# Layer 2's third weight in seven quarter products per pair of tiles, with new orders, weight loads and residual loads, in a four-layer graph network kernel

## The chip, the cores and the metric

The kernel runs on one core of one Trainium2 chip. The metric is the device time of one execution in microseconds (us), as the median of several runs. The core's engines are named as the profile names them: PE is TensorE (its weight loads are PEld), DVE is VectorE, ACT is ScalarE, POOL is GpSimd and SP is SyncE. Each runs its own list of instructions, and they wait for each other by semaphores.

## The reference

There are 128 graphs of 64 nodes with 512 features each, and a 64x64 adjacency matrix per graph. Four graph layers run one after the other, each on relu(layernorm(x)), with a residual sum. The layer that the change is about is the third (number 2):

```
# --- layer 2 ---
h = jnp.maximum(_layernorm(x, axis=-1), 0.0)
x = x + _L2_gnn_ref(h, adj, L2_gnn_Wv, L2_gnn_bv, L2_gnn_aw, L2_gnn_ab, L2_gnn_Wk, L2_gnn_bk)

def _L2_gnn_ref(X, A, Wv, bv, aw, ab, Wk, bk):
    Xw = X @ Wv + bv
    sj = Xw @ aw[:d, 0]
    si = Xw @ aw[d:, 0]
    e = jax.nn.leaky_relu(sj[:, None, :] + si[:, :, None] + ab[0], negative_slope=0.2)
    alpha_matrix = A * jnp.exp(e)
    transition = alpha_matrix / (jnp.sum(alpha_matrix, axis=-1, keepdims=True) + 1e-12)
    H = jnp.zeros(...)
    Xk = X
    for k in range(Wk.shape[0]):          # three weights of 512x512
        H = H + Xk @ Wk[k] + bk[k]
        Xk = jnp.einsum('bij,bjd->bid', transition, Xk)
    return jax.nn.relu(H)
```

Layer 0 is a hypergraph convolution with two weights (512 to 1024 to 512) and a layer norm between them, layer 1 a graph convolution with three weights, layer 3 a mean over neighbours and one weight of 1024 to 512.

## The kernel before, in words

Two graphs are stacked to a tile of 128 rows; 64 tiles in 16 groups of four (t = 0 to 3), two pairs (u = 0 and 1) in a group. A layer runs over all groups before the next begins; x goes to memory and back between layers. Within a layer, each engine's program is a loop over groups whose body follows a table written by hand, such as `order_seven` (layer 0 from its third group on) or `order_diffuse` (layer 2). An entry is a step and a tile or pair, and each engine issues its part of that step when it comes to the entry: ("p6", 0) on PE is a product, on ACT and DVE what copies or sums it. A step with `_n` belongs to the next group, so that groups overlap. The last group of a layer has a table of its own (`last_diffuse` between layers 2 and 3). Some engines' orders are the same table with their own exceptions.

Matmuls run in two parts of each operand, a high and a low one (`_hi`, `_lo`). `product` is three matmuls (L704, L705, L706): high by high, high by low, low by high. ACT makes the high part by a copy (L1006), DVE or POOL the low part by a difference (L1338, L1738).

Seven products instead of eight per pair. For a product of two tiles with two weights, layers 0, 2 and 3 take the pair as a 2x2 block matrix and form it from seven block products (steps p1 to p7) of sums that DVE builds of the input's blocks (`sums`, `s5`) and of the weights' blocks (T1 to T4, L1606). c11, c12, c21 and c22 are DVE's sums of the products. In layer 2 that holds for Wk[1] and Wk[2] together. Its third weight, Wk[0] (W0), is taken by `lin0`: ACT copies the bias into the accumulator (`seed`), and `linear` adds four blocks of 128 rows by 512 columns for each tile:

```
def linear(bank, t, place, start=True, stop=True, **checks):
    for k in range(KB):
        last = product(ps[:, t, bank, :], col_hi[:, t, k * P:(k + 1) * P], col_lo[:, t, k * P:(k + 1) * P],
                       w_hi[:, place, k, :], w_lo[:, place, k, :], ...)
```

Then `adj1` and `adj0` apply the transition matrix (made by DVE and ACT from scores: `sj`, `alpha`, `tt`), and ACT takes the relu (`adj0`, L1003).

Weights for layers 2 and 3 are loaded by ACT's queue in batches (`BATCHES`, `load0` to `load6`) into a few buffers and split into their parts one by one (`stage`, steps numbered 0 to 31), at places in the tables that `STAGING` lists. Layer 3's weights take the room of layer 2's in its last group, as soon as PE has used them there.

SP issues the transfers of a group in this order: the next group's x, the adjacency (L645), in layers 2 and 3 the four tiles of the residual (L656), then the stores of this group's result (L661). The adjacency load waits in layer 0 for the last reader of the buffer, in layer 2 for the scaling of the edge weights (L1565). In layer 0 DVE's step `hprep` reads the adjacency of the next group (L1369, incidence matrix).

Of the kernel before, what the change touches and what calls it, by code (L numbers as in the profile page):

```python
# [25 lines left out]
P = 128  # L26
# [13 lines left out]
def order_hyper():  # L40
    return [
        ("lin1", 0), ("mid", 0), ("adj0", 3), ("lin1", 1), ("mid", 1), ("adj0hi", 3), ("midnorm", 0),
        ("midnorm", 1), ("resid", 0), ("lin1", 2), ("resid", 1), ("tra", 0), ("seedb", 0), ("lin1", 3), ("mid", 2),
        ("tra", 1), ("mid", 3), ("resid", 2), ("seedb", 1), ("midnorm", 2), ("trb", 0), ("lina", 0),
        ("hprep_n", 0), ("lina", 1), ("stats_n", 0), ("hprep_n", 1), ("midnorm", 3), ("tra", 2), ("hprep_n", 2),
        ("trb", 1), ("tra", 3), ("seedb", 2), ("hprep_n", 3), ("resid", 3), ("seedb", 3), ("linb", 0),
        ("binc_n", 0), ("binc_n", 1), ("trb", 2), ("binc_n", 2), ("lina", 2), ("stats_n", 1), ("stats_n", 2),
        ("linb", 1), ("lina", 3), ("stats_n", 3), ("adjb", 0), ("trb", 3), ("norm_n", 0), ("norm_n", 1),
        ("hyp_n", 0), ("binc_n", 3), ("norm_n", 2), ("linb", 2), ("split_n", 0), ("adjb", 1), ("hyp_n", 1),
        ("split_n", 1), ("linb", 3), ("split_n", 2), ("adjb", 2), ("hyp_n", 2), ("adj0_n", 0), ("adj0hi_n", 0),  # L50
        ("adjb", 3), ("hyp_n", 3), ("adj0hi_n", 1), ("deg_n", 0), ("adj0_n", 1), ("adj0_n", 2), ("adj0hi_n", 2),
        ("norm_n", 3), ("deg_n", 1), ("split_n", 3),
    ]
# [37 lines left out]


# [110 lines left out]
RAW = 4  # L203
# [1807 lines left out]
```

## Time and profile before

| | |
|---|---|
| median of 3 runs | 2592.27 us (2591.56 to 2592.81) |
| the profiled execution, its time and span | 2591.5 us |
| runs' median over that span | 0.8 us |
| PE busy | 2554.0 us, 12770 matmuls |
| PE's weight loads | 2138.6 us, beside the matmuls |
| DVE, ACT, POOL busy | 1796.6, 1494.4, 1637.7 us |
| mean granted clock of PE | 0.998 |

Busy time of an engine is the time in which an instruction is in it. PE's matmuls overlap: one is listed with some 0.39 us and the next starts 0.23 us later, so that what a row of matmuls costs is read from start to start, not from the mean length. The granted clock is a share of 2.4 GHz. The page gives the profiled execution's own time as its span; what lies around the span is not on it, and the runs' median is 0.8 us above it.

### The profile page before, as it was taken

The page shows a single profiled execution, that of the slowest core. Times are in us where ns is not written, and L with a number is a line of the kernel's source. Part 1 is how long each engine was busy: PE and PEld are TensorE (multiplying, and loading weights), DVE is VectorE, ACT ScalarE, POOL GpSimd, SP SyncE. Part 2 cuts the span into 40 slices and gives each one's busy share as a digit, 9 for nine tenths or more (in the row PEclk, how much of TensorE's full clock was granted, in tenths as well). Part 3 has the DMA queues.
Part 4 walks back from the last instruction along what each step waited for, and adds up shares of the span by engine and source line. Part 5 has one row for each costly group of instructions (what it writes and reads, how often), then busy time and mean ns, then how long its engine had stood idle before and what let it go on. Part 6 is the DMA issues. An engine that isn't in the chain of part 4 may idle for free.

```text
span 2591.5 us, 45988 instructions
## 1 busy us (share of the span) xinstructions
PE 2554.0 (99%) x12770; PEld 2138.6 (83%) x12770; DVE 1796.6 (69%) x4137; ACT 1494.4 (58%) x2775; POOL 1637.7 (63%) x2532
## 2 busy tenths in 40 slices
PE   7999999999999999999999999999999999999999
PEld 6878888888888888888888888888888887788887
DVE  7777777777777676666566667666776766677776
ACT  5555555555555664544444546665656656666665
POOL 7686666666666663333333336777677677877776
PEclk9999999999999999999999999999999999999999
DMA  4111111111111321111111122222222223444443
GB/s 135 55 60 46 42 38 42 45 39 43 42 43 48 112 68 53 51 53 51 49 51 53 47 80 77 76 87 91 78 98 77 90 86 108 139 137 146 158 136 119
DMA packets 146546, 197.41 MB, mean 76 GB/s; under 512 B 55603, under 2 KB 55603, under 8 KB 146486
## 3 DMA queue, kind: packets, MB, share of 16 engines
q1 hardware_dynamic: 138560, 183.55, 21.9%
q10 hardware_dynamic: 7926, 13.13, 1.6%
q8 instruction: 28, 0.46, 0.1%
q14 instruction: 32, 0.26, 0.0%
HBM read 129.52 MB, written 67.11 MB: 76 GB/s over the span
## 4 chain that ended last, share of the span: by engine, by line
PE 87%; DVE 5%; issue 3%; POOL 2%; DMA 2%; ACT 1%; SPq 1%; DVEq 0%; ACTq 0%; POOLq 0%
PE ps L704 25%; PE ps L706 24%; PE ps L705 24%; PE ps L721 6%; PE ps L746 4%; PE ps L724 2%; DVE stats L1464 1%; DMA adj_in<-adj_t 1%; DVE wide L1359 1%; POOL w_lo L1738 1%; DVE wide L1416 0%; SPq L645 0%; DMA x_res<-out 0%; POOL x_res L1881 0%; POOL row_lo L1738 0%
## 5 line engine op out<-in xcount | busy, mean ns | idle before, releaser
L704 PE MATMUL ps<-w_hi,col_hi 128*128 128x512 f32 x2152 | 858.1, 399 | 4.0 <-DVE w_lo L1338 1.5
L706 PE MATMUL ps<-w_hi,col_lo 128*128 128x512 f32 x2152 | 842.2, 391 | 0.0
L705 PE MATMUL ps<-w_lo,col_hi 128*128 128x512 f32 x2152 | 840.4, 391 | 0.0
L706 PEld LDWEIGHTS ps<-w_hi,col_lo 128*128 128x128 f32 x2152 | 404.8, 188 | 87.9
L704 PEld LDWEIGHTS ps<-w_hi,col_hi 128*128 128x128 f32 x2152 | 405.2, 188 | 82.5 <-issue 3.8
L705 PEld LDWEIGHTS ps<-w_lo,col_hi 128*128 128x128 f32 x2152 | 405.9, 189 | 77.4
L1006 ACT ACTIVATE col_hi<-ps 128x512 fp32r<-128x512 f32 x456 | 258.9, 577 | 177.3 <-PE ps L724 89.8
L1767 POOL TENSOR_TENSOR var_eps<-moments,eps_ln 128x1 f32<-128x1 f32 x256 | 52.6, 205 | 422.1 <-DVE moments L1355 422.0
L704 PE MATMUL ps<-w_hi 128*128 128x512 f32 x736 | 300.5, 408 | 12.3 <-DVE wide L1359 5.5
L706 PE MATMUL ps<-w_hi,w_lo 128*128 128x512 f32 x736 | 288.7, 392 | 0.0
L705 PE MATMUL ps<-w_lo,w_hi 128*128 128x512 f32 x736 | 287.7, 391 | 0.0
L1738 POOL TENSOR_TENSOR row_lo<-normed,row_hi 128x512 fp32r<-128x512 f32 x160 | 207.5, 1297 | 95.5 <-ACT row_hi L1006 94.7
L721 PE MATMUL ps<-adj_both,row_hi 128*128 128x256 f32 x1024 | 247.4, 329 | 0.9 <-DVE deg L1399 0.8
L724 PE MATMUL ps<-adj_both,row_lo 128*128 128x128 f32 x1024 | 228.4, 223 | 0.0
L1338 DVE TENSOR_TENSOR col_lo<-ps,col_hi 128x512 fp32r<-128x512 f32 (+1 forms) x256 | 163.4, 648 | 68.3 <-ACT col_hi L1006 68.2
L721 PEld LDWEIGHTS ps<-adj_both,row_hi 128*128 128x128 f32 x1024 | 193.9, 189 | 10.0 <-issue 3.2
L724 PEld LDWEIGHTS ps<-adj_both,row_lo 128*128 128x128 f32 x1024 | 196.8, 192 | 5.6
L1006 ACT ACTIVATE wide<-ps 128x512 f32<-128x512 f32 (+1 forms) x248 | 133.5, 539 | 109.6 <-PE ps L706 50.8
L1003 ACT ACTIVATE row_hi<-ps 128x512 fp32r<-128x512 f32 x128 | 76.5, 597 | 204.6 <-PE ps L706 204.5
L1342 DVE TENSOR_TENSOR wide<-ps,col_hi 128x512 f32<-128x512 f32 x200 | 137.1, 686 | 76.4 <-ACT col_hi L1006 75.1
L1352 DVE BATCH_NORM_STATS2 stats<-x_in 128x6 f32<-128x512 f32 x256 | 174.9, 683 | 21.6 <-DMA x_in<-out 19.7
L704 PEld LDWEIGHTS ps<-w_hi 128*128 128x128 f32 x736 | 138.7, 188 | 49.7 <-DVE wide L1359 11.1
(191 smaller groups left out, 5223.9 us busy)
## 6 DMA issues: line engine op xcount, KB each, us to landing
out<-x_res SPq DMA_DIRECT2D x256, 256.0 KB, 2.0
x_in<-out SPq DMA_DIRECT2D x192, 256.0 KB, 2.8
x_res<-out SPq DMA_DIRECT2D x128, 256.0 KB, 3.2
x_in<-x SPq DMA_DIRECT2D x64, 256.0 KB, 2.6
adj_in<-adj_t SPq DMA_DIRECT2D x96, 64.0 KB, 2.4
raw<-wk ACTq DMA_DIRECT2D x14, 256.0 KB, 3.6
raw<-w ACTq DMA_DIRECT2D x12, 256.0 KB, 2.7
raw<-w_t ACTq DMA_DIRECT2D x10, 256.0 KB, 3.9
```

The lines of the kernel that those rows point to most:

```text
L704: nc.tensor.matmul(out_ap, lhs_hi, rhs_hi, start=start, stop=False, **checks)
L705: nc.tensor.matmul(out_ap, lhs_hi, rhs_lo, start=False, stop=False, **checks)
L706: return nc.tensor.matmul(out_ap, lhs_lo, rhs_hi, start=False, stop=stop, **checks)
L721: nc.tensor.matmul(at, row_hi[:, t, k * P:(k + 1) * P], adj_both[:, t, :, :].rearrange("p h n -> p (h n)"), start=k % 2 == 0, stop=False, ...
L724: last = nc.tensor.matmul(at[:, 0:P], row_lo[:, t, k * P:(k + 1) * P], adj_hi[:, t, :], start=False, stop=True, skip_group_check=True)
L746: last = nc.tensor.transpose(ps[:, t, 0, k * P:(k + 1) * P], rows[:, k * P:(k + 1) * P], ident[:])
L1003: return nc.scalar.activation(out_ap, in_ap, ACT.Relu)
L1006: return nc.scalar.activation(out_ap, in_ap, ACT.Copy)
L1338: return V.tensor_tensor(out_ap, full, f32(hi), ALU.subtract)
L1342: V.tensor_tensor(blocks(left), halves(t)[0], blocks(f32(col_hi[:, t, :])), ALU.subtract).then_inc(left_done, 1)
L1352: V.bn_stats(stats[:, t, 0:6], x_in[:, t, :]).then_inc(s["stats"], 1)
L1738: return Q.tensor_tensor(out_ap, full, f32(hi), ALU.subtract)
```

## The change

The third weight of layer 2 is taken as a 2x2 matrix of quarters of 256x256 (Z11, Z12, Z21, Z22), and a pair of tiles by it in seven products of quarters. `quarter` is two blocks of 128 rows by 256 columns, so six matmuls. The steps are z1 (one quarter), z6 (two), z7 (one), z3 (two) and z4 (one). The sums of the input's quarters are those that the pair's other seven products already use (`sum_hi`). ZT1 to ZT4 are differences of the weight's quarters that DVE makes once (`make_zed`). Between the products ACT copies 256 columns of an accumulator to the other (`z1`, with the bias' second half), and to `z_at` (`z6`), and DVE makes two sums of 256 columns (`z6`, `z7`); ACT's `zseed` copies only 256 columns of the bias.

The weights' steps become 35, their batches six; layer 3's B11 is no longer staged before layer 2's last group, but in it like its other parts. SP issues the residual loads ahead of the adjacency loads. Nine of the ten tables of orders are new, all but `last_mean`; the rows below show what that means where the prediction speaks of it.

```diff
 def order_seven():
     return [
-        ("p6", 0), ("c11", 0), ("p5", 0), ("resid", 0), ("hprep_n", 0), ("s5", 0), ("adj0hi", 3), ("adj0", 3),
+        ("p6", 0), ("hprep_n", 0), ("resid", 0), ("adj0", 3), ("sumsplit0", 1), ("c11", 0), ("s5", 0), ("p5", 0),
...
 def order_diffuse():
     return [
-        ("stats_n", 0), ("seed", 1), ("p1", 1), ("p2", 1), ("stats_n", 1), ("adj1", 0), ("adj1", 1), ("p6", 1),
+        ("zseed", 0), ("p1", 1), ("adj1", 0), ("z1", 0), ("adj1", 1), ("stats_n", 0), ("p2", 1), ("z6", 0),
+        ("p6", 1), ("stats_n", 1), ("z7", 0), ("z3", 0), ("c11", 1), ("norm_n", 0), ("s5", 1), ("p5", 1),
...
-FINAL = [(3, op, j) for j in range(2) for op in ("B21", "T1", "T2", "T3", "B22", "T4")]
+FINAL = [(3, op, j) for j in range(2) for op in ("B11", "B21", "T1", "T2", "T3", "B22", "T4")]
...
-BATCHES = [(0, 4, 0), (4, 8, 6), (8, 12, 12), (12, 14, 14), (14, 16, 16), (16, 20, 20), (20, 24, 26)]
+BATCHES = [(0, 4, 0), (4, 8, 6), (8, 12, 12), (12, 14, 17), (14, 18, 21), (18, 22, 28)]
...
-    (2, 0): {0: "load4", 22: 18, 34: 19},
-    (2, -1): {1: "load5", 5: 20, 8: 21, 12: 22, 14: 23, 19: 24, 22: 25, 31: "load6", 34: 26, 36: 27, 40: 28, 42: 29,
-              44: 30, 45: 31},
+    (2, -1): {0: "load4", 8: (21, 22), 9: 23, 14: (24, 25), 15: 26, 21: 27, 27: "load5", 31: (28, 29), 32: 30,
+              35: (31, 32), 42: 33, 46: 34},
...
-                if nxt[0] in (2, 3):
-                    load_adj(*nxt)
                 if layer >= 2:
                     for t in range(SLOTS):
                         load_residual(layer, g, t)
+                if nxt[0] in (2, 3):
+                    load_adj(*nxt)
...
+            def quarter(slot, half, lhs_hi, lhs_lo, op):
+                hi, lo = operand(2, op, 0)
+                for j in range(2):
+                    of = slice(j * 2 * P, (j + 1) * 2 * P)
+                    last = product(ps[:, slot, 1, half * 2 * P:(half + 1) * 2 * P], lhs_hi[:, j * P:(j + 1) * P],
+                                   lhs_lo[:, j * P:(j + 1) * P], hi[:, of], lo[:, of], start=False, stop=j == 1,
...
-                if name == "lin0":
-                    wait_pair(pe, "seeded", "b" if t % 2 else "a", 2, g, u)
...
+                if name == "z6":
+                    pe.wait_ge(s2["z_copied"], np_(2, g, t))
+                    if first(g):
+                        wait_operand(pe, 2, "ZT2")
+                    quarter(b, 0, sum_hi[t][:, 1, :], sum_lo[t][:, 1, :], "ZT2")
+                    quarter(a, 1, sum_hi[t][:, 0, :], sum_lo[t][:, 0, :], "ZT1").then_inc(s2["z_products"], 1)
+                if name == "z7":
+                    pe.wait_ge(s2["z_summed"], 2 * np_(2, g, t) - 1)
+                    quarter(b, 0, sum_hi[t][:, 2, :], sum_lo[t][:, 2, :], "ZT3").then_inc(s2["z_products"], 1)
...
+                if name == "z1":
+                    wait_z(act, "z1", g, t)
+                    act.wait_ge(sp2["rowb_lo"], np_(2, g, t))
+                    copy(ps[:, 2 * t, 1, 0:2 * P], ps[:, 2 * t + 1, 1, 0:2 * P])
+                    copy(ps[:, 2 * t, 1, 2 * P:F], bk_bc[:, 2 * P:F]).then_inc(s2["z_copied"], 1)
...
+                if name == "z6":
+                    dve.wait_ge(s2["z_temp"], np_(2, g, t))
+                    V.tensor_tensor(ps[:, 2 * t, 1, 2 * P:F], ps[:, 2 * t + 1, 1, 0:2 * P], z_at(t), ALU.add
+                                    ).then_inc(s2["z_summed"], 1)
```

PE in layer 2's loop, at the first block of a tile's `lin0` (row_hi and adj_both belong to `adj1`, w_hi with col_hi to a weight's product). Before:

```order
L462 ISA
L704 MATMUL ps<-w_hi,col_hi 128x512
L705 MATMUL ps<-w_lo,col_hi 128x512
L706 MATMUL ps<-w_hi,col_lo 128x512
L704 MATMUL ps<-w_hi,col_hi 128x512
L705 MATMUL ps<-w_lo,col_hi 128x512
L706 MATMUL ps<-w_hi,col_lo 128x512
```

After, z1 of the first pair between the two `adj1` steps (the lines of `product` are now L728 to L730):

```order
L728 MATMUL ps<-row_hi,adj_both 128x512
L729 MATMUL ps<-row_lo,adj_both 128x512
L730 MATMUL ps<-row_hi,adj_both 128x512
L728 MATMUL ps<-w_hi,col_hi 128x256
L729 MATMUL ps<-w_lo,col_hi 128x256
L730 MATMUL ps<-w_hi,col_lo 128x256
L728 MATMUL ps<-w_hi,col_hi 128x256
L729 MATMUL ps<-w_lo,col_hi 128x256
L730 MATMUL ps<-w_hi,col_lo 128x256
L728 MATMUL ps<-row_hi,adj_both 128x512
```

The 512-column rows of the third weight are gone, and rows of 256 columns stand in their place, each still with a weight load of its own.

DVE at the head of layer 0's loop (L608 and L632 are the loop's). L1359 is the scaled p6, L1441 c11, L1369 `hprep` of the next group, the second L1359 s5. Before:

```order
L1359 SCALAR_TENSOR_TENSOR wide<-ps,deg,vecs 128x512
L471 ISA
L471 REGISTER_ALU
L1441 SCALAR_TENSOR_TENSOR wide<-ps,deg,wide 128x512
L1366 ISA
L1368 ISA
L1369 TENSOR_SCALAR inc_t,size<-adj_in 128x128
L471 REGISTER_ALU
L1432 REGISTER_ALU
L1359 SCALAR_TENSOR_TENSOR wide<-ps,deg,vecs 128x512
L1402 ISA
L1403 TENSOR_TENSOR wide<-ps,wide 128x512
```

After (L1427 is p6 and s5, L1437 `hprep`, L1509 c11):

```order
L1427 SCALAR_TENSOR_TENSOR wide<-ps,deg,vecs 128x512
L1434 ISA
L1436 ISA
L1437 TENSOR_SCALAR inc_t,size<-adj_in 128x128
L480 ISA
L480 REGISTER_ALU
L1509 SCALAR_TENSOR_TENSOR wide<-ps,deg,wide 128x512
L480 REGISTER_ALU
L1500 REGISTER_ALU
L1427 SCALAR_TENSOR_TENSOR wide<-ps,deg,vecs 128x512
L1436 REGISTER_ALU
L1437 TENSOR_SCALAR inc_t,size<-adj_in 128x128
```

The read of the adjacency has moved ahead of c11, directly behind p6.

ACT in layer 2's last group, from the last four weight loads on (L1060 is the normalisation of the next layer's rows, w_hi<-raw a weight's high part, L1003 a relu). Before:

```order
L1033 DMA raw<-w_t 128x512 x4
L1006 ACTIVATE wide<-ps 128x256
L1006 ACTIVATE col_hi<-ps 128x256
L1006 ACTIVATE w_hi<-raw 128x512
L1003 ACTIVATE wide<-ps 128x512
L1006 ACTIVATE w_hi<-normed 128x512
L1003 ACTIVATE wide<-ps 128x512
L1060 ACTIVATE x_in<-x_in,shift,rstd 128x512
L1006 ACTIVATE w_hi<-vecs 128x512 x2
L1006 ACTIVATE w_hi<-normed 128x512
L1060 ACTIVATE x_in<-x_in,shift,rstd 128x512
```

After (L1091 the loads, L1118 the normalisation, ps<-ps and ps<-bk_bc the copies of z1):

```order
L1091 DMA raw<-w_t 128x512 x4
L1118 ACTIVATE x_in<-x_in,shift,rstd 128x512
L1062 ACTIVATE row_hi<-wide 128x512
L1062 ACTIVATE ps<-ps 128x256
L1062 ACTIVATE ps<-bk_bc 128x256
L1062 ACTIVATE w_hi<-raw 128x512 x2
L1062 ACTIVATE w_hi<-normed 128x512
L1062 ACTIVATE col_hi<-ps 128x512
L1062 ACTIVATE wide<-ps 128x256
L1062 ACTIVATE row_hi<-normed 128x512
```

A normalisation now stands directly behind the loads and ahead of the first weight copy, and z1's two copies behind it.

## Rows read from the trace of the kernel before

**Rows 1.** The page, busy time of each engine over the span.
```profile
PE 2554.0 (99%) x12770; PEld 2138.6 (83%) x12770; DVE 1796.6 (69%) x4137; ACT 1494.4 (58%) x2775; POOL 1637.7 (63%) x2532
```

**Rows 2.** The page, the chain that ended last, shares by engine.
```profile
PE 87%; DVE 5%; issue 3%; POOL 2%; DMA 2%; ACT 1%; SPq 1%; DVEq 0%; ACTq 0%; POOLq 0%
```

**Rows 3.** Windows: span, its length, busy of PE, PEld, DVE, ACT, POOL, clock.
```profile
1746.40:1784.70 38.30, 38.30 (x182) 31.50 (x181) 26.10 (x66) 23.75 (x48) 27.55 (x37) 1.00 0.26 86
2168.00:2210.30 42.30, 35.41 (x153) 27.66 (x152) 26.08 (x59) 25.18 (x49) 35.83 (x41) 0.94 0.39 131
565.50:618.20 52.70, 52.26 (x266) 43.50 (x265) 39.39 (x101) 29.76 (x51) 35.09 (x61) 1.00 0.13 42
```

**Rows 4.** Timeline of PE in layer 2: start, length, instruction.
```profile
1600.60 0.39 PE L704 MATMUL ps<-w_hi,col_hi 128*128 128x512 f32 x1
...
1603.09 0.39 PE L706 MATMUL ps<-w_hi,col_lo 128*128 128x512 f32 x1
```

**Rows 5.** Timeline of PE, transposed mix of layer 1.
```profile
1001.67 0.22 PE L724 MATMUL ps<-adj_both,row_lo 128*128 128x128 f32 x1
1001.73 0.34 PE L721 MATMUL ps<-adj_both,row_hi 128*128 128x256 f32 x1
...
1002.19 0.34 PE L721 MATMUL ps<-adj_both,row_hi 128*128 128x256 f32 x1
```

**Rows 6.** Timeline of PE's weight loads in the same stretch.
```profile
1001.67 0.19 PEld L721 LDWEIGHTS ps<-adj_both,row_hi 128*128 128x128 f32 x1
...
1002.24 0.19 PEld L724 LDWEIGHTS ps<-adj_both,row_lo 128*128 128x128 f32 x1
1002.37 0.19 PEld L704 LDWEIGHTS ps<-w_hi,col_hi 128*128 128x128 f32 x1
```

**Rows 7.** Instructions by line and form: busy us, mean ns, idle before.
```profile
L1344 DVE TENSOR_TENSOR col_lo<-ps,wide 128x512 fp32r<-128x512 f32 x200 | 138.3, 692 | 6.9
L1006 ACT ACTIVATE ps<-bk_bc 128x512 f32<-128x512 f32 x64 | 37.9, 592 | 0.8 <-DVE row_lo L1338 0.8
L1510 DVE TENSOR_TENSOR vecs<-ps,wide 128x256 f32<-128x256 f32 x64 | 26.7, 417 | 7.8 <-ACT col_hi L1006 7.7
L1006 ACT ACTIVATE wide<-ps 128x256 f32<-128x256 f32 x64 | 24.7, 385 | 24.3 <-PE ps L746 22.3
```

**Rows 8.** Waits of all engines: us in total, times, longest.
```profile
POOL x_res L1881 <- DMA x_res<-out: 33.7, 15, 2.8
DVE inc_t L1369 <- DMA adj_in<-adj_t: 9.0, 12, 0.9
PE ps L704 <- DVE wide L1359: 5.5, 13, 0.5
```

**Rows 9.** Waits of SP's queue.
```profile
SPq L645 <- DVE wide L1565: 170.0, 16, 12.5
```

**Rows 10.** Timeline of SP's queue, head of a layer 0 group.
```profile
566.41 1.45 SPq L645 DMA_DIRECT2D adj_in<-adj_t  x2
```

**Rows 11.** Timeline of DVE, head of the same layer 0 group.
```profile
568.16 0.74 DVE L1441 SCALAR_TENSOR_TENSOR wide<-ps,deg,wide 128x512 f32<-128x512 f32 x1
569.80 0.29 DVE L1369 TENSOR_SCALAR_CACHE_REDUCE inc_t<-adj_in 128x128 fp32r<-128x128 f32 x1 [0.90 <-DMA adj_in<-adj_t]
...
579.00 0.73 DVE L1359 SCALAR_TENSOR_TENSOR wide<-ps,deg,vecs 128x512 f32<-128x512 f32 x1
```

**Rows 12.** Timeline of PE between layers 2 and 3.
```profile
2201.22 0.66 PE L746 MATMUL ps<-ident,x_in 128*128 128x128 f32 x4 [2.86 <-ACT x_in L1060]
...
2202.37 0.63 PE L706 MATMUL ps<-w_hi,col_lo 128*128 128x512 f32 x1
2202.80 0.63 PE L704 MATMUL ps<-w_hi,col_hi 128*128 128x512 f32 x1
```

**Rows 13.** Timeline of ACT between layers 2 and 3.
```profile
2198.34 0.63 ACT L1006 ACTIVATE w_hi<-raw 128x512 fp32r<-128x512 f32 x1 [3.41 <-DMA raw<-w_t]
```

**Rows 14.** Instructions by line and form, POOL's weight parts.
```profile
L1738 POOL TENSOR_TENSOR w_lo<-raw,w_hi 128x512 fp32r<-128x512 f32 x48 | 62.6, 1314 | 45.4 <-ACT w_hi L1006 45.4
```

More of the change, by code:

```diff
@@ L560, in load_of @@
             layer, op, j = STEPS[step]
-            name = {"T1": "B12", "T2": "B22", "T3": "B12", "T4": "B21"}.get(op, op)
-            return max(i for i, load in enumerate(LOADS) if load == (layer, name, j) and (STEPS[step] in LATE) == (8 <= i < 16))
+            return LOADS.index((layer, KEPT_IN.get(op, op), j), 0 if STEPS[step] in EARLY else 2 * len(QUARTERS))
         def source(i):
             layer, op, j = LOADS[i]
-            if op == "W0":
-                return wk[0, j * P:(j + 1) * P, :]
+            if op[0] == "Z":
+                row, col = (op[1] == "2") * 2 * P, (op[2] == "2") * 2 * P
+                return wk[0, row:row + 2 * P, col:col + 2 * P].rearrange("(j p) f -> p j f", p=P)
             row = (2 * (op[1] == "2") + j) * P
@@ L980, in vector_sums @@
                     if h:
[L981 removed]
+                        pe.wait_ge(s["vec_out"], 4)
                 else:
@@ L1047, in stage @@
                     wait_load(act, load_of(step))
-                copy(w_hi[:, place, k, :], full_of(step)).then_inc(sw["hi"], 1)
+                copy(operand(layer, op, j)[0], full_of(step)).then_inc(sw["hi"], 1)
             def normalise(layer, g, t):
@@ L1293, in body @@
                         stage_seven(what)
-                    what = staged(layer, g, place)
-                    if isinstance(what, str):
-                        load_weights(int(what.removeprefix("load")))
-                    elif what is not None:
-                        stage(what)
+                    for what in staged(layer, g, place):
+                        if isinstance(what, str):
+                            load_weights(int(what.removeprefix("load")))
+                        else:
+                            stage(what)
             for a, b, v in ((0, 8, gamma_c), (8, 16, beta_c), (16, 20, bv_c), (20, 28, aw_c)):
@@ L1608, in make @@
                 layer, op, j = STEPS[step]
+                if op[0] == "Z":
+                    make_zed(step)
+                    return
                 t1, t2, b21 = (STEPS.index((layer, name, j)) for name in ("T1", "T2", "B21"))
-                quarter = {name: LOADS.index((layer, name, j), 0 if layer == 2 else 16) for name in QUARTERS}
+                quarter = {name: LOADS.index((layer, name, j)) for name in QUARTERS}
                 raws = {name: raw_of(i) for name, i in quarter.items()}
@@ L1638, in body @@
                         make_seven(what)
-                    what = staged(layer, g, place)
-                    if isinstance(what, int) and STEPS[what][1][0] == "T":
-                        make(what)
+                    for what in staged(layer, g, place):
+                        if isinstance(what, int) and "T" in STEPS[what][1] and STEPS[what][1] != "ZT4":
+                            make(what)
                     if layer == 0 and isinstance(g, int) and g in (0, 1) and (name, t) == VECTORS_AT:
@@ L1915, in body @@
                         stage_seven(what)
-                    what = staged(layer, g, place)
-                    if isinstance(what, int):
-                        stage(what)
+                    for what in staged(layer, g, place):
+                        if isinstance(what, int):
+                            stage(what)
                     if layer == 0 and first(g):
```

239 lines of the change are left out of this document (158 added, 81 removed), and 91 rows, old and new, of tables (LEAK, STAGING).

## The prediction

> **What bounds the kernel now.** I read the page's busy shares first, then the chain, the windows, the waits, and last the timelines at three places. TensorE (PE) is busy for 2554.0 of the span's 2591.5 us [rows 1], and 87% of the chain that ended last lies on it, with DVE at 5% the next [rows 2]. The reader should see two things there: a change gains little more than it takes out of PE's own list, and every engine but PE can only cost time, by being late. The windows say where PE does lose time [rows 3]. One group of layer 2's loop, 1746.40 to 1784.70, has PE busy without a gap at the full granted clock. One group of layer 0's loop, 565.50 to 618.20, lacks 0.44 us. The passage from layer 2 to layer 3, 2168.00 to 2210.30, lacks 6.9 us of 42.3 and has the clock at 0.94. So layer 2's third weight is worth what its matmuls take from start to start, and the new orders can harm at the two other places.
>
> **The matmuls of the third weight.** A 512-column matmul follows the one before it after 0.226 us: 1600.60 to 1603.09 is eleven steps [rows 4]. Before, a pair of tiles takes 24 of these: 24 x 0.2264 = 5.43 us. After, it takes seven quarter products of six matmuls, 42 of 256 columns. No stretch of the trace has a run of 256-column matmuls that each have a 128x128 load of their own. The nearest rows are the transposed mixes of layer 1, a 256-column matmul and a 128-column one in turn, each with its load. Two pairs take from 1001.73 to 1002.19, 0.23 us each [rows 5], and the loads in that stretch from 1001.67 to 1002.24 for five steps of 0.114 [rows 6]. The columns of such a pair (384) are fewer than a 512-column matmul's, and it takes no less time; so there the loads set the pace, at 0.115 us each. The lower bound is half of the 512-column step, 0.113; the upper one the longest space between two loads of that stretch, 0.13 (1002.24 to 1002.37). I take 0.115, since every 256-column matmul is preceded by exactly one load as in those pairs: 42 x 0.115 = 4.83 us. The gain is 0.60 us a pair, over 16 groups of two pairs 19.3 us; by the bounds 21.7 us gained to 0.8 lost.
>
> A load for the next matmul starts together with the running one (1001.67 for both [rows 5, 6]); were the loads not hidden so, each of the 42 matmuls would bear its own, the pair would take 42 x (0.113 + 0.114) = 9.5 us, and the 32 pairs 131 us more than now. The Trainium skill, page "TensorE: Matmul & The Clock Gate", section "Part 3: Packing small matmuls", states that a weight load overlaps a running matmul only where the two use different row groups; here both use all 128 rows. It is the strongest rule against this change, since twice as many loads per column would lie bare. The trace contradicts it, by the two starts at 1001.67; I leave it 1 in 100.
>
> **Layer 2's other engines.** Per pair ACT loses two bias copies of 512 columns (0.592 each [rows 7]) and gains four of 256 (0.385); DVE gains two 256-column sums (0.417 each [rows 7]). That is ACT +0.7 us a group and DVE +1.7, on 23.75 and 26.10 us of 38.30 busy [rows 3]: room in sum. In order it is tighter, since each of the four steps waits for the one before: PE's z1, two ACT copies, PE's z6, ACT's copy, DVE's sum, PE's z7 and z3, DVE's sum, PE's z4. Between z6 and z7 PE has p6, six matmuls of 512 columns = 1.36 us; ACT's copy and DVE's sum need 0.385 + 0.417 = 0.80. They have 0.56 us to spare, less than one operation of 0.6 us that happens to run ahead of them on either engine. So PE waits there sometimes: nothing at best; with one 512-column operation ahead on each engine 0.59 + 0.69 - 0.56 = 0.7 us [rows 7]. I set the upper bound at a third of the pairs, 8 us, and take 3, since each engine has a third of the loop idle; the lower bound is 0.
>
> The residual loads. POOL waits 33.7 us for them now [rows 8], and the adjacency load in front of them on SP's queue waits 170.0 us for DVE's last edge product [rows 9]. With the residual loads first, POOL's 33.7 us go; POOL is busy 27.55 of 38.30 us [rows 3], and PE waited for nothing in that window, so this is worth nothing now. If PE did wait for these sums, 33.7 us would be the most. The adjacency load comes behind four more issues on SP, but still waits longest for the edge product: nothing either.
>
> **The head of layer 0's group.** The chain of this group goes over the adjacency load of the next group. SP issues it at 566.41 [rows 10], once the last stores are out, and DVE's incidence step can't run before it lands, 569.80 [rows 11]. Before, DVE does c11 (568.16, L1441) in that time, then waits 0.90, then does s5, and so on without a gap to the scaling of p6 for the second pair at 579.00; PE waits for that scaling 13 times, 5.5 us in all [rows 8]. After, the incidence step stands directly behind p6's scaling, with c11 behind it (DVE's rows in the change). DVE then stands from 568.16 to 569.80, 1.64 us in place of 0.90, and c11's 0.7 is late at everything that follows. The same operations lie between there and 579.00, so PE waits about 0.7 us more at the second pair's p7: in the 12 groups that show the wait for the load [rows 8], +8.4 us. Bounds: 0, if PE itself arrives later there or the load is earlier; 13 x 0.74 = 9.6.
>
> **From layer 2 to layer 3.** Before, PE waits 2.86 us at 2201.22 for a row that ACT normalises late, then runs at half clock, 0.43 us a matmul (2202.37 to 2202.80 [rows 12]); ACT's normalisation stands behind a weight copy that waits 3.41 us for the last four loads [rows 13]. After, that normalisation stands ahead of the copy (ACT's rows in the change), but the two behind it come some 15 operations later, and two more weights (B11) are split in this group: 2 x 1.3 us more on POOL [rows 14], which is the fullest engine beside PE here (35.83 of 42.30 [rows 3]). ACT issues these loads only when POOL has split the last weight of layer 3's first half; z1's copies of the second pair stand behind that wait, and PE's z6 behind them. I lay the stalls out at some 7 us plus a stretch of half clock, about what is lost now: 0, bounds -5 and +5. The loads and splits of layers 0 and 1 move by some places in groups where PE waits for none of them: 0, bounds -3 and +3.
>
> **Sum**, against the profiled execution's 2591.5: -19.3 + 8.4 + 3 + 0 = -7.9, span 2583.6. The runs' median of 2592.27 lies 0.8 above the span, so 2584.4.
>
> **Rivals.**
> (a) The head of layer 0 loses nothing, because PE's new order (p5 later, p3 and p4 ahead of relu work) shifts its need for the second pair too: 2584.4 - 8.4 = 2576.0. For it: only 0.42 us a wait separates PE and DVE now, and the whole order is new. Against it: DVE's list between the two is the same length.
> (b) The z chain stalls PE in layer 2's loop at its bound, 8 us, and the passage to layer 3 loses 5 more: 2584.4 + 5 + 5 = 2594.4; with the loop alone 2589.4. For it: 0.56 us of spare on engines whose operations are longer than that. Against it: both engines have a third of the loop idle.
> (c) Slower: loads at their own pace. If a 128x128 load can't follow the last one faster than 0.13 us in a long run (the upper bound above), the 42 matmuls take 5.46 us, the gain is gone and the losses stay: 2584.4 + 19.3 + 0.8 = 2604.5. It cancels the forecast at 0.121 us a matmul ((5.43 - 11.4/32) / 42) and makes the kernel slower by 0.2% at 0.125. For it: loads that end in a row with other work show 0.13; against it: five in a row at 0.114.
> (d) The change doesn't take the matmuls' time that it takes away, because the loads lie bare: 2592.3 + 131 + 11.4 = 2735. The rows at 1001.67 speak against it.
>
> **How the numbers follow.** I give the forecast 0.47 (2579 to 2588), (a) 0.20, (b) 0.21, (c) 0.08, (d) 0.01, and 0.03 to a new wait of more than 10 us in the orders of layers 0 and 1, where I found none. The time is the forecast's. The range reaches down past (a) with a cadence of 0.113, 2573.5, and up over (b) to 2597; outside stay (c), (d), half of the new waits and the few cases in which (a), the lower cadence and a better passage come together. A measurement can tell about 0.2%, 5.2 us: faster than 2587.1 are the forecast nearly whole (0.43) and (a); the rest of it, (b) and a few of the new waits give the same; (c), (d) and the other waits are slower.
>
> **What would show it.** In the profile after: 256-column matmuls of layer 2 at 0.115 us from start to start (0.113 and 0.13 decide the gain); one group of layer 2's loop at 37.3 us (38.30 - 1.20 + 0.2) with PE idle under 0.3; DVE's incidence step in layer 0 waiting about 1.6 us for its DMA in place of 0.75 (9.0 / 12), and PE waiting about 1.1 us for the scaled p6 of the second pair; POOL's wait for the residual loads gone; idle PE of about 7 us between layers 2 and 3. The forecast fails if the wait at the head of layer 0 isn't there, if the z chain stalls PE by more than half a microsecond a group, or if the passage to layer 3 grows by more than 5.

## The result, and the profile after

The changed kernel takes 2599.07 us (median of 10 runs, 2598.47 to 2599.85) against 2592.45 us for the kernel before on the same chips: a ratio of 1.0027, 95% interval 1.0018 to 1.0035. It is slower by 0.27%, where 0.3% faster was forecast. The profiled execution has a span of 2596.9 us, 5.4 above that of before.

The page of the changed kernel, busy time of each engine and the chain's shares (for [rows 1, 2]):

```profile
PE 2544.1 (98%) x13346; PEld 2154.3 (83%) x13346; DVE 1843.8 (71%) x4206; ACT 1494.5 (58%) x2842; POOL 1646.9 (63%) x2535
...
PE 86%; DVE 5%; issue 3%; POOL 2%; DMA 2%; ACT 1%; SPq 1%; DVEq 0%; ACTq 0%; POOLq 0%
```

PE is busy 9.9 us less, and the span is longer all the same. Where, the windows tell. Both kernels are cut at the last store of a layer, and at those around the passage from layer 2 to layer 3; the columns are the stretch, its length, then the busy time of PE, PEld, DVE, ACT and POOL, and the granted clock. Before:

```profile
0.00:884.40 884.40, 860.43 (x4297) 714.66 (x4298) 661.71 (x1643) 501.92 (x841) 611.06 (x1020) 1.00 0.18 55
884.40:1587.20 702.80, 702.80 (x3834) 608.69 (x3833) 441.42 (x788) 354.37 (x659) 280.46 (x464) 1.00 0.17 56
1587.20:2168.00 580.80, 580.29 (x2731) 478.21 (x2730) 394.61 (x1004) 362.20 (x731) 418.57 (x545) 1.00 0.26 86
2168.00:2235.80 67.80, 60.91 (x269) 48.65 (x268) 42.53 (x96) 41.36 (x81) 57.85 (x74) 0.95 0.39 131
2235.80:2591.50 355.70, 349.58 (x1647) 288.43 (x1645) 256.33 (x608) 234.54 (x465) 269.71 (x432) 0.99 0.44 141
```

After, and below them one group of layer 2 and one of layer 0 (for [rows 3]):

```profile
0.00:891.40 891.40, 863.97 (x4295) 713.68 (x4296) 670.29 (x1644) 508.06 (x841) 612.29 (x1019) 1.00 0.17 55
891.40:1594.70 703.30, 703.22 (x3839) 609.53 (x3838) 446.10 (x798) 355.38 (x661) 277.19 (x465) 1.00 0.18 56
1594.70:2177.70 583.00, 570.56 (x3267) 494.23 (x3266) 429.79 (x1059) 365.87 (x792) 431.17 (x546) 1.00 0.25 85
2177.70:2243.50 65.80, 59.05 (x310) 48.81 (x309) 44.16 (x97) 42.58 (x89) 59.26 (x76) 1.00 0.40 135
2243.50:2596.90 353.40, 347.28 (x1641) 288.08 (x1640) 253.44 (x609) 222.65 (x464) 266.96 (x432) 0.99 0.43 142
...
1752.70:1791.30 38.60, 37.64 (x218) 32.62 (x217) 28.59 (x71) 24.08 (x53) 28.21 (x36) 1.00 0.25 85
...
623.40:676.70 53.30, 52.73 (x266) 43.67 (x265) 40.34 (x102) 30.32 (x51) 35.13 (x61) 1.00 0.13 42
```

Layer 0 lost 7.0 us, layer 1 0.5; layer 2, which was to gain, lost 2.2; the passage gained 2.0 and layer 3 2.3. The line to look at is layer 2's: PE's busy time fell by 9.7 us, but PE, almost without a gap before (0.5 us), is idle for 12.4 us now, up to 1 us in 13 of the 16 groups. The waits say for whom (us in total, times, longest):

```profile
PEld ps L962 <- DVE wide L1633: 18.1, 13, 1.4
...
DVE inc_t L1437 <- DMA adj_in<-adj_t: 16.2, 12, 1.5
...
PE ps L962 <- DVE wide L1633: 12.4, 13, 1.0
...
PE ps L728 <- DVE wide L1427: 6.1, 20, 0.4
```

L962 is PE's transposes of the second pair's transition matrix (`tt`), L1633 the end of DVE's `alpha`. That wait wasn't there before. The other two lines answer to [rows 8]: the wait for the adjacency in layer 0 grew from 9.0 to 16.2 us, 1.35 a time, and PE waits for L1427 (before L1359) 20 times in place of 13, none of them longer than 0.4 us. POOL's wait for the residual loads is gone from the list.

What makes `alpha` late shows in the timelines of one group: start, length, engine and instruction, and in brackets what ended the idle time before. DVE:

```profile
1764.93 0.61 DVE L1615 SCALAR_TENSOR_TENSOR wide<-ps,score,block_ones 128x128 f32<-128x128 f32 x2 [0.38 <-PE ps L955]
1765.58 0.42 DVE L1618 SCALAR_TENSOR_TENSOR wide<-wide 128x256 f32<-128x256 f32 x1
1766.14 1.79 DVE L1606 SCALAR_TENSOR_TENSOR beta_bc<-x_in,vj_bc 128x512 f32<-128x512 f32 x1
...
1767.87 0.68 DVE L1591 TENSOR_TENSOR normed<-ps,normed 128x512 f32<-128x512 f32 x1
1768.47 0.28 DVE L1625 SCALAR_TENSOR_TENSOR wide<-wide,adj_in 128x128 f32<-128x128 f32 x1
...
1769.00 1.13 DVE L1628 TENSOR_SCALAR score<-score 128x2 f32<-128x2 f32 x1
...
1770.37 0.48 DVE L1633 TENSOR_SCALAR wide<-wide,score 128x128 f32<-128x128 f32 x2
```

POOL in the same stretch:

```profile
1766.09 1.30 POOL L1977 TENSOR_TENSOR normed<-x_in,vi_bc 128x512 f32<-128x512 f32 x1 [1.49 <-ACT x_in L1118]
1768.74 1.36 POOL L1848 TENSOR_TENSOR row_lo<-wide,row_hi 128x512 fp32r<-128x512 f32 x1 [1.36 <-ACT row_hi L1062]
```

And PE:

```profile
1770.90 0.44 PE L962 MATMUL ps<-ident,wide 128*128 128x128 f32 x2 [0.96 <-DVE wide L1633]
```

Two things stand here. In DVE's list a score (L1606) and c22 (L1591) stand between `sj` (L1615, L1618) and `alpha` (L1625 to L1633). And two of these instructions are far longer than their work. The score takes 1.79 us where the shortest ones take 0.68; it begins just after a product on POOL and ends 0.54 us after that has ended. L1628, on two columns, takes 1.13 us (0.17 at other times) and ends 0.03 us after POOL's L1848 has.

The matmuls of the third weight, timeline of PE (for [rows 5]):

```profile
1758.27 0.28 PE L729 MATMUL ps<-w_lo,w_hi 128*128 128x256 f32 x1
...
1759.47 0.28 PE L730 MATMUL ps<-w_hi,w_lo 128*128 128x256 f32 x1
```

Ten steps in 1.20 us: 0.120 from start to start, inside my bounds (0.113 to 0.13), above the 0.115 that I took.

And the head of layer 0 on DVE (for [rows 11]):

```profile
625.51 0.75 DVE L1427 SCALAR_TENSOR_TENSOR wide<-ps,deg,vecs 128x512 f32<-128x512 f32 x1 [1.15 <-PE ps L730]
627.65 0.29 DVE L1437 TENSOR_SCALAR_CACHE_REDUCE inc_t<-adj_in 128x128 fp32r<-128x128 f32 x1 [1.39 <-DMA adj_in<-adj_t]
...
627.89 0.75 DVE L1509 SCALAR_TENSOR_TENSOR wide<-ps,deg,wide 128x512 f32<-128x512 f32 x1
628.55 0.74 DVE L1427 SCALAR_TENSOR_TENSOR wide<-ps,deg,vecs 128x512 f32<-128x512 f32 x1
```

The incidence step stands at the adjacency's landing for 1.39 us with c11 (L1509) and s5 behind it, as forecast. Where PE pays for it wasn't forecast. PE in the same group:

```profile
629.35 0.50 PE L728 MATMUL ps<-w_hi 128*128 128x512 f32 x1 [0.22 <-DVE wide L1427]
...
638.35 0.50 PE L728 MATMUL ps<-w_hi 128*128 128x512 f32 x1 [0.35 <-DVE wide L1427]
```

The second wait, for the scaled p6 of the second pair, was there before (0.44 us) and hasn't grown. The first, for s5, is new: that matmul starts 0.61 us after the one before it, in place of 0.23.

### The profile page after: what moved, and what is told of

Its sections match the earlier page's. It is cut to its first block, busy times and chain, and to the rows that moved or that the text cites. A ratio compares the mean times of both kernels' runs of the same rounds, so it can differ in the third digit from the quotient of the medians.

```text
span 2596.9 us, 47425 instructions
## 1 busy us (share of the span) xinstructions
PE 2544.1 (98%) x13346; PEld 2154.3 (83%) x13346; DVE 1843.8 (71%) x4206; ACT 1494.5 (58%) x2842; POOL 1646.9 (63%) x2535
## 4 chain that ended last, share of the span: by engine, by line
PE 86%; DVE 5%; issue 3%; POOL 2%; DMA 2%; ACT 1%; SPq 1%; DVEq 0%; ACTq 0%; POOLq 0%
PE ps L728 25%; PE ps L730 24%; PE ps L729 24%; PE ps L745 6%; PE ps L781 4%; PE ps L748 2%; DVE stats L1532 1%; DMA adj_in<-adj_t 1%; DVE wide L1427 1%; DVE score L1628 1%; DMA raw<-w_t 0%; ACT x_in L1118 0%; PE ps L962 0%; SPq L669 0%; DVE x_res L1542 0%
## 5 line engine op out<-in xcount | busy, mean ns | idle before, releaser
L728 PE MATMUL ps<-w_hi,col_hi 128*128 128x512 f32 (+1 forms) x2024 | 797.5, 394 | 4.2 <-DVE w_lo L1406 1.5
L730 PE MATMUL ps<-w_hi,col_lo 128*128 128x512 f32 (+1 forms) x2024 | 777.3, 384 | 0.0
L729 PE MATMUL ps<-w_lo,col_hi 128*128 128x512 f32 (+1 forms) x2024 | 776.1, 383 | 0.0
L730 PEld LDWEIGHTS ps<-w_hi,col_lo 128*128 128x128 f32 x2024 | 380.5, 188 | 78.1
L728 PEld LDWEIGHTS ps<-w_hi,col_hi 128*128 128x128 f32 x2024 | 380.9, 188 | 77.2 <-issue 6.9
L728 PE MATMUL ps<-w_hi 128*128 128x512 f32 (+1 forms) x992 | 372.3, 375 | 12.3 <-DVE wide L1427 6.1
L730 PE MATMUL ps<-w_hi,w_lo 128*128 128x512 f32 (+1 forms) x992 | 360.3, 363 | 0.0
L729 PE MATMUL ps<-w_lo,w_hi 128*128 128x512 f32 (+1 forms) x992 | 360.2, 363 | 0.0
L1848 POOL TENSOR_TENSOR row_lo<-normed,row_hi 128x512 fp32r<-128x512 f32 x160 | 207.8, 1299 | 181.0 <-ACT row_hi L1062 179.6
L728 PEld LDWEIGHTS ps<-w_hi 128*128 128x128 f32 x992 | 187.1, 189 | 51.7 <-DVE wide L1427 17.0
L1848 POOL TENSOR_TENSOR w_lo<-vecs,w_hi 128x512 fp32r<-128x512 f32 x130 | 165.5, 1294 | 80.3 <-ACT w_hi L1062 80.2
L730 PEld LDWEIGHTS ps<-w_hi,w_lo 128*128 128x128 f32 x992 | 186.9, 188 | 30.8
L729 PEld LDWEIGHTS ps<-w_lo,w_hi 128*128 128x128 f32 x992 | 187.6, 189 | 23.8
L1554 DVE SCALAR_TENSOR_TENSOR row_lo<-ps,row_hi 128x512 fp32r<-128x512 f32 x128 | 88.0, 687 | 165.3 <-ACT row_hi L1059 165.3
```

Source lines behind the costliest of these rows:

```text
L728: nc.tensor.matmul(out_ap, lhs_hi, rhs_hi, start=start, stop=False, **checks)
L729: nc.tensor.matmul(out_ap, lhs_hi, rhs_lo, start=False, stop=False, **checks)
L730: return nc.tensor.matmul(out_ap, lhs_lo, rhs_hi, start=False, stop=stop, **checks)
L1554: V.scalar_tensor_tensor(row_lo[:, t, :], ps[:, t, 1, :], 0.0, f32(row_hi[:, t, :]), ALU.max, ALU.subtract).then_inc(s1[f"row{c}_lo"], 1)
L1848: return Q.tensor_tensor(out_ap, full, f32(hi), ALU.subtract)
```

## The experiments

Four theories were to be told apart: that `alpha` is late by its place on DVE, or by what it reads; that POOL holds DVE, or not; that the incidence step's place cost layer 0, or PE's own order; that the 0.120 us are the loads' pace, or the columns'.

**Alpha ahead of the second score.** DVE alone gets another order in layer 2:

```diff
-ENGINE_ORDERS = {}
+def moved(order, step, to, after=False):
+    rest = [s for s in order if s != step]
+    at = rest.index(to) + after
+    return rest[:at] + [step] + rest[at:]
+
+ENGINE_ORDERS = {("DVE", 2, "mid"): moved(order_diffuse(), ("alpha", 1), ("score_n", 1))}
```

> The changed kernel, but DVE alone does alpha of the second pair ahead of the second score (and so ahead of c22) in layer 2's loop. Theory A: PE's wait of 1.1 us at the transposes of the transition matrix, once a group, comes from alpha being late on DVE, behind two score instructions and c22, some of which stand still while POOL runs; then the wait goes, one group of layer 2's loop falls from 38.6 to about 37.5 us and the time by about 15 us to 2584. Rival B: alpha is late because what it reads is late (ACT's exponential, the adjacency behind the residual loads); then the group stays at 38.6 and the time at 2599.

Measured: 2584.32 us, ratio to the kernel before 0.9967 (0.9955 to 0.9979), 14.8 us less than the changed kernel. One group of layer 2:

```profile
1750.98:1788.44 37.46, 37.46 (x218) 32.75 (x217) 26.76 (x71) 23.94 (x53) 28.47 (x37) 1.00 0.26 87
```

PE has no gap left. Nothing that `alpha` reads was moved, so it was its place that made it late; rival B falls.

**POOL's product short.** The score's product on POOL, and ACT's sum of it, over 32 of 512 columns; the scores leave out the rest:

```diff
-                    part = normed[:, 2 * (t % 2) + 1, :]
+                    part = normed[:, 2 * (t % 2) + 1, 0:32]
...
-                    Q.tensor_tensor(normed[:, 2 * (t % 2) + 1, :], x_in[:, t, :], vi_bc[:], ALU.mult).then_inc(s2["s_p"], 1)
+                    Q.tensor_tensor(normed[:, 2 * (t % 2) + 1, 0:32], x_in[:, t, 0:32], vi_bc[:, 0:32], ALU.mult).then_inc(s2["s_p"], 1)
```

> The changed kernel with the score's product on POOL, and ACT's sum of it, over 32 of 512 columns only, so the scores leave out the rest; every instruction and wait stays. Theory A: DVE's score instructions of 1.4 to 1.8 us are held by POOL's product of 1.3 us that runs beside them; with POOL's shortened they fall to about 0.7 us all, alpha comes 2 us earlier and PE's wait at the transposes goes, one group of layer 2 at about 37.5 us. Rival C: the order of DVE's list alone makes alpha late and POOL has no part; then the score instructions stay at 1.4 to 1.8 us and PE's wait at about 1 us.

Measured: 2587.59 us in one run. DVE's scores in one group, by line and form (busy us, mean ns), here:

```profile
L1606 DVE SCALAR_TENSOR_TENSOR beta_bc<-x_in,vj_bc 128x512 f32<-128x512 f32 x4 | 2.8, 698 | 0.1
```

and in the changed kernel:

```profile
L1606 DVE SCALAR_TENSOR_TENSOR beta_bc<-x_in,vj_bc 128x512 f32<-128x512 f32 x4 | 5.6, 1410 | 0.1
```

DVE's order, its instructions and their sizes are the same in both; with POOL's product shortened the scores take half the time and PE's wait at the transposes is off the list of PE's waits; a group takes 37.70 us. So POOL does hold DVE's scores, and rival C falls. Either cure alone takes the wait away: in the changed kernel `alpha` makes PE wait only where its place and the hold come together. (ACT's sum is shorter here too; that it brings `alpha` forward isn't excluded, but `alpha` waited for nothing on ACT in the timeline above.)

**The incidence step behind c11**, as before the change, on DVE alone in layer 0:

```diff
+ENGINE_ORDERS = {("DVE", 0, "mid"): moved(order_seven(), ("hprep_n", 0), ("c11", 0), after=True)}
```

> The changed kernel, but DVE alone does the first incidence step of layer 0's loop behind c11, as before the change. Theory A: the step's wait for the adjacency, 1.4 us in place of 0.75, is all that the head of layer 0 lost; PE's two waits in a group (0.4 for s5 and 0.5 for the scaled p6 of the second pair) fall by 0.5 us together, the group from 53.28 to 52.75 us, the time by 6 to 7 us to 2592.5. Rival D: PE's own new order in layer 0 costs it; then the group stays at 53.3.

Measured: 2591.79 us, ratio 0.9997 (0.9988 to 1.0006), 7.3 us less than the changed kernel. The step's wait for its load falls back to 8.3 us in all, and one group of layer 0 to 52.6:

```profile
618.60:671.20 52.60, 52.24 (x265) 43.72 (x264) 40.76 (x101) 30.24 (x51) 35.03 (x61) 1.00 0.13 42
```

That is all of layer 0's loss; PE's new order cost nothing there.

**Both moves**, the two dictionaries above in one:

> The changed kernel with both of DVE's moves: alpha ahead of the second score in layer 2, the first incidence step behind c11 in layer 0. If the two losses are apart, as theory A has it, the gains add: 2599 - 14.8 - 7.3 = 2577, a ratio of 0.994 to the kernel before. Rival: one of the two waits only hides the other's slack, and the sum is short by more than 3 us.

Measured: 2576.74 us, ratio 0.9938 (0.9924 to 0.9951). The two gains add to within 0.3 us; this version beats both kernels. Its windows, layer 2's loop and the passage:

```profile
1587.70:2155.30 567.60, 567.60 (x3267) 495.32 (x3266) 404.74 (x1059) 363.58 (x792) 434.12 (x546) 1.00 0.26 87
2155.30:2221.10 65.80, 58.97 (x310) 48.82 (x309) 44.86 (x97) 42.52 (x89) 59.22 (x76) 1.00 0.41 135
```

**The incidence step behind s5 too:**

```diff
-                 ("DVE", 0, "mid"): moved(order_seven(), ("hprep_n", 0), ("c11", 0), after=True)}
+                 ("DVE", 0, "mid"): moved(order_seven(), ("hprep_n", 0), ("s5", 0), after=True)}
```

> As the run with both moves, but the first incidence step stands behind s5 as well, so that nothing that PE waits for stands behind the adjacency's landing. If the wait for this load also set what PE lost at this place before the change (0.4 us at p7 of the second pair), a group of layer 0 falls from 52.7 to about 52.2 us and the time by 6 more to about 2571. Rival: what stands behind s5 (the normalisation's statistics) sets it, and the time stays at 2577; or the incidence matrix comes too late for its own readers, and it is above.

Measured: 2578.95 us, ratio 0.9948 (0.9934 to 0.9961): 2.2 us more than with the step behind c11, not 6 less. PE's wait for the scaled product is 4.2 us in both, and a group of layer 0 takes 52.80 us in place of 52.60. So the load's landing isn't what sets the wait that was there before the change too; what does stays open.

**SP's order undone** in the changed kernel:

```diff
+                if nxt[0] in (2, 3):
+                    load_adj(*nxt)
                 if layer >= 2:
                     for t in range(SLOTS):
                         load_residual(layer, g, t)
-                if nxt[0] in (2, 3):
-                    load_adj(*nxt)
```

> The changed kernel with SP's order undone: the adjacency loads ahead of the residual loads again in layers 2 and 3. Theory: POOL's wait for the residual loads comes back (about 30 us over layer 2), but PE waits for none of it; the time stays within 2 us of 2599. Rival: the new order is what made layer 3's groups shorter (23.60 for 23.68 us) or made layer 2's alpha late; then layer 3 goes back to 23.68, or PE's wait at the transposes changes by more than 0.2 us a group.

Measured: 2701.91 us, ratio 1.0419 (1.0405 to 1.0434). I had thought this worth nothing, and it is the largest effect of the study. A group of layer 2 and one of layer 3 (before the change 23.7 us):

```profile
1796.80:1836.60 39.80, 38.29 (x218) 32.54 (x217) 28.67 (x71) 24.37 (x53) 28.18 (x37) 1.00 0.25 82
2410.60:2440.70 30.10, 26.51 (x118) 21.55 (x117) 18.34 (x44) 16.29 (x34) 19.24 (x31) 0.94 0.35 119
```

and two of its waits:

```profile
POOL x_res L1999 <- DMA x_res<-out: 74.6, 15, 5.4
...
PE ps L728 <- POOL row_lo L1848: 55.6, 15, 4.1
```

SP's adjacency load waits there for POOL's split of the last one (141.5 us in all on SP's queue; 101.2 in the changed kernel, where the residual loads are issued ahead of it), and the residual loads stand behind it; POOL waits up to 5.4 us for them in layer 3, its `row_lo` stands behind that wait, and PE waits up to 4.1 us for `row_lo`. The new orders need the residual loads first.

**SP's order alone**, the same edit the other way round in the kernel before:

> The kernel before with SP's order of the change alone: the residual loads ahead of the adjacency loads in layers 2 and 3. Theory, as in the prediction: POOL's wait of 33.7 us for the residual loads goes, PE waited for none of it, the time stays within 2 us of 2592. Rival: what undoing this order cost in the changed kernel (109 us over the kernel before, most of it in layer 3) is what the order is worth in any kernel; then the kernel before gains tens of us by it, or at least layer 3's 23.68 us a group fall.

Measured: 2591.27 us, ratio 0.9997 (0.9988 to 1.0006). POOL's wait for these loads is gone from the list, layer 3's groups stay at 23.68 us, the time can't be told from before. So the move is worth nothing with the old orders and 103 us with the new: it is the condition of the new orders, not a gain beside them.

**Alpha late in the kernel before**, behind both scores and c22:

```diff
+ENGINE_ORDERS = {("DVE", 2, "mid"): moved(order_diffuse(), ("alpha", 1), ("c22", 1), after=True)}
```

> The kernel before, with DVE alone doing alpha of the second pair behind both scores and c22 in layer 2's loop, as the changed kernel does. PE's transposes of the transition matrix start at 1723.08 in a group and alpha's last instruction ends at 1722.32, so 0.76 us are to spare; two scores at 0.69 each and c22 at 0.68 are 2.06 us, so theory A has PE wait at least 1.3 us a group more (more if POOL holds the scores): a group of 38.27 becomes 39.6 or more, the time 2611 or more. Rival: alpha's place alone does little, and it takes the quarter products' chain to make it late; the group stays at 38.3 to 38.6.

Measured: 2653.86 us, ratio 1.0237 (1.0224 to 1.0251). PE waits at the transposes (here L933) as in the changed kernel, only longer, and in a group of 42.0 us the granted clock falls to 0.96:

```profile
PE ps L933 <- DVE wide L1571: 40.9, 15, 3.5
```

```profile
1752.00:1794.00 42.00, 39.55 (x180) 32.50 (x180) 26.57 (x67) 23.39 (x47) 26.84 (x36) 0.96 0.23 78
```

The time is 61 us longer, more than these waits: behind such a wait the matmuls run at half clock, 0.43 us from start to start (1784.12 to 1784.55, after a wait of 2.45 us; the granted clock is 0.60 from 1781.9 to 1786.0). More stands ahead of `alpha` here than in the changed kernel: two scores, a low part and c22, in place of one score and c22. In the group of 1734 both scores run unheld, at 0.68 and 0.69 us, and PE waits 2.85 us all the same. So neither the quarter products nor held scores are needed for this loss; a place far enough back makes it in the kernel before too.

**A weight copy staged later** in the last group of layer 2 of the kernel before:

```diff
-    (2, -1): {..., 31: "load6", 34: 26, 36: 27, 40: 28, 42: 29, ...},
+    (2, -1): {..., 31: "load6", 39: 26, 40: 27, 41: 28, 42: 29, ...},
```

> The kernel before, but in layer 2's last group the first weight copy after the last loads is staged behind the next layer's third normalisation instead of ahead of it (places 39, 40 and 41 for 34, 36 and 40). Theory A: the weight copy's wait for its load is what held the normalisation, PE's 2.9 us wait and the half clock after it; PE then waits less there, the passage to layer 3 shortens by 3 us or more and the time falls to 2589. Rival: POOL's weight parts set the passage; what is later on ACT makes them later still, and PE's wait for POOL's weight parts grows by as much.

Measured: 2591.77 us, ratio 0.9993 (0.9984 to 1.0003). In the passage PE's wait for the normalised row falls from 2.9 to 0.7 us, its waits for POOL's weight parts grow from 2.6 to 4.2, and the passage takes 66.9 us in place of 67.8, its clock still 0.95. Nearer to the rival: the two hide each other for the most part.

**Fewer columns in the quarter products**, 128 and then 192 of 256; the sums leave out the rest (the edit for 128):

```diff
-                    of = slice(j * 2 * P, (j + 1) * 2 * P)
-                    last = product(ps[:, slot, 1, half * 2 * P:(half + 1) * 2 * P], ...
+                    of = slice(j * 2 * P, j * 2 * P + P)
+                    last = product(ps[:, slot, 1, half * 2 * P:half * 2 * P + P], ...
```

> The changed kernel with half of the columns in every matmul of the quarter products (128 in place of 256), so their sums leave out half of the columns; number of matmuls and loads unchanged. Theory A: the 0.120 us from start to start is the pace of the 128x128 loads; the step stays at 0.12 us and one group of layer 2's loop at 38.6. Rival E: it is the pace of 256 columns; the step falls to 0.06 to 0.07 us and the group by some 4 to 5 us, unless other engines' waits fill it.

> The changed kernel with 192 of 256 columns in every matmul of the quarter products (the sums leave out the rest). With 128 columns the step from start to start was 0.112 us, with 256 it is 0.120. Theory F: the step is the longer of the load's pace (0.112) and of the columns (0.120 / 256 = 0.47 ns each, 0.090 at 192); then it is 0.112 here. Rival G: the load's pace itself grows with the columns that stream beside it; then it is about 0.116.

Measured: 2589.73 and 2590.52 us in one run each. The timeline of PE with 128 columns, ten steps in 1.12 us:

```profile
1755.83 0.27 PE L729 MATMUL ps<-w_lo,w_hi 128*128 128x128 f32 x1
...
1756.95 0.28 PE L730 MATMUL ps<-w_hi,w_lo 128*128 128x128 f32 x1
```

and with 192, ten steps in 1.11 us:

```profile
1756.38 0.27 PE L729 MATMUL ps<-w_lo,w_hi 128*128 128x192 f32 x1
...
1757.49 0.27 PE L730 MATMUL ps<-w_hi,w_lo 128*128 128x192 f32 x1
```

Neither of the first run's theories held: the step fell, but only to 0.112. It doesn't change between 128 and 192 columns, so 0.111 to 0.112 is the loads' pace (theory F), and what the step grows by up to 256, to 0.120, comes with the columns. Why 256 columns take 0.007 more than half of the 0.226 of 512 isn't settled.

## Why the prediction was wrong

The step that failed is the one on layer 2's other engines. Its own account, from the profiled windows: 3 us for waits in layer 2's loop, with an upper bound of 8; measured 583.0 - 567.6 = 15.4, the changed kernel's loop less the one with both moves, in which PE has no gap; 12.4 of it are listed waits. I had costed the new chain of quarter products, z6 to z7, which cost nothing: with `alpha` moved PE waits nowhere in the loop. I hadn't followed the old chain through the new table: `sj`, `alpha`, transposes. The slack could be read in the trace of before: `alpha` ends at 1722.32, and the transposes start 0.76 us later.

```profile
1721.84 0.48 DVE L1565 TENSOR_SCALAR wide<-wide,score 128x128 f32<-128x128 f32 x2
...
1723.08 0.38 PE L927 MATMUL ps<-ident,wide 128*128 128x128 f32 x2
```

The change's table could be read too (the score and c22 stand ahead of `alpha`), but the only lengths that the prediction has for DVE's operations are unheld ones. The mean that should have warned me was on the trace of before: the score, L1538, 128x512, at 0.97 us, where other 128x512 instructions of DVE take 0.69 [rows 7]. It was a mean over two kinds, some 0.69 and 1.6 to 1.8 us, alone and beside POOL:

```profile
L1538 DVE SCALAR_TENSOR_TENSOR beta_bc<-x_in,vj_bc 128x512 f32<-128x512 f32 x64 | 61.9, 968 | 1.4
...
1704.17 1.29 POOL L1881 TENSOR_TENSOR x_res<-x_res,wide 128x512 f32<-128x512 f32 x1 [1.85 <-ACT wide L1003]
...
1703.53 0.68 DVE L1538 SCALAR_TENSOR_TENSOR beta_bc<-x_in,vj_bc 128x512 f32<-128x512 f32 x1
1704.26 1.76 DVE L1538 SCALAR_TENSOR_TENSOR beta_bc<-x_in,vj_bc 128x512 f32<-128x512 f32 x1
```

**The matmuls.** Right in kind, too large: 0.60 us a pair forecast at 0.115 a step, 0.39 at the measured 0.120 (5.43 - 42 x 0.120). Layer 2's loop gains 13.2 us (580.8 to 567.6, with both moves) in place of 19.3, the second term that was off. My 0.115 was half of a pair of a 256- and a 128-column matmul; the steps measured for the two, 0.120 and 0.112, add up to that pair's 0.23, so it too was a mean over two kinds. Neither (c) nor (d) came: no step near 0.13, no bare load.

**The head of layer 0.** Right in size and in the step that causes it: +8.4 forecast, +7.0 measured in the layer, 7.3 given back when the step was moved. Wrong in where PE pays: I had it wait 1.1 us for the scaled p6 of the second pair; that wait is 0.35, no longer than before, and PE waits for s5 of the first pair instead. Rival (a), that nothing is lost, fell.

**The passage to layer 3.** Inside its bounds: 0 forecast, -2.0 measured. PE is idle for 6.75 us there, as laid out (7), but in pieces of 1.2 us and less, and the granted clock stays at 1.00 where it was 0.95: the stretch of half clock that I added didn't come. That many short waits in place of one long one kept the clock fits the half clock behind the 2.86 us wait here before and behind the 2.45 us one in the run with `alpha` late, but no run was made for it.

**The residual loads.** "Worth nothing" held for the edit by itself and was wrong as a statement on the changed kernel, whose orders rest on it.

The sum as measured: -13.2 + 15.4 + 7.0 - 2.0 + 0.5 - 2.3 = +5.4 us. The last two, layers 1 and 3, I had at nothing, and no run takes them apart. Of the 13.3 us between forecast and result, 12.4 are waits in layer 2's loop beyond the 3 I gave them, 6.1 are its matmuls, and the rest gives 5.2 back. Rival (b) had the sign of the wait in layer 2's loop, but on another chain and at half of its size. Of the slower cases I held (c) the likeliest, and it was the wrong one. What the loop could lose was bounded by the stalls I had found, not by the distance between `alpha` and the transposes, 0.76 us in the kernel before.

## What to carry to other kernels

When a change rewrites an order, walk every chain on which the bounding engine waits, the ones that the change doesn't name first: for each, the slack in the trace of before and what the new list puts ahead of its producer. Read a mean that is above its neighbours' for the same shape as two kinds of instructions, and find what runs beside the long ones. And undo each part of a change alone: one worth nothing in the kernel before can be what the other parts stand on.

## What the runs showed of the hardware

DVE stands still while POOL works, for some instructions. The score on DVE (two operands in SBUF) takes 0.68 to 0.69 us alone and 1.44 to 1.80 us beside a product of POOL, and with POOL's product cut to 32 columns it is 0.70 on average in a group. Others aren't held: a row's statistics (L1420, one operand) take their usual 0.68 us from 1757.69, while POOL works from 1757.14 to 1758.44. L1628, also with one operand, does end with POOL's instruction (1.13 us); no run shows why. The Trainium skill, page "SBUF — State Buffer", section "SBUF: two separate sides", states that DVE and GpSimd share one pair of ports under an exclusive lock, which a DVE instruction with two SBUF inputs needs against a GpSimd instruction that reads SBUF, and that the one that comes second waits for the whole instruction of the other. The trace agrees: the score at 1766.14 starts 0.05 us after POOL's product and ends 0.54 us after it. It was the rule to weigh against this change's order, and I hadn't.

The pace of 128x128 loads behind each other is 0.111 to 0.112 us (128 and 192 columns), and a 256-column matmul with its own load takes 0.120: by an estimate from these rows, which takes the step as proportional to the columns down to the loads' pace, nothing is gained below some 240 columns (0.112 / 0.120 x 256). No run lies between 192 and 256.
